# Edge norms, scatters, picks and quotient steps spread over the groups of a graph layer, and W2's block sums moved from GpSimd to VectorE

## The chip, the cores and the metric

The kernel runs on one core of one Trainium2 chip, as one program. The metric is the device time of one execution in microseconds, lower is better.

## What is computed

A graph layer on 10,000 nodes of 768 features with 2,500 edges, pre-normalised:

```python
h = maximum(layernorm(x), 0)
msg = relu(h[src]) + 1e-7
alpha = segment_softmax(msg * t, dst, N)          # per feature, over the edges of one target node
agg = segment_sum(msg * alpha, dst, N)
z = (agg + h) @ W1 + b1                           # 768 -> 1536
z = relu((z - bn_mean) * rsqrt(bn_var + 1e-5) * bn_gamma + bn_beta)
out = x + h + (z @ W2 + b2)                       # 1536 -> 768
```

## The kernel before

**Groups.** The nodes are taken in a sorted order in which those without incoming edges come first. They are worked off in 20 groups of 500 nodes (four tiles of 125 rows). Groups 15 to 19 hold the nodes that can have edges. A group g on TensorE is a *first product* (12 blocks of W1's columns, each in 18 matmuls of float16 high and low parts, in six steps i = 0 to 5 of two blocks) and a *second product* (14 *slots* of 18 matmuls, by a Strassen-like scheme of seven products for which sums of blocks of W2 and of the hidden values are formed). The rows of group g+1 are transposed on TensorE, in six jobs, between the slots of group g.

**Who does what in a group.** ScalarE (L766 to L819) normalises rows, applies the hidden layer's relu, and casts high parts. VectorE (L1057 to L1082) forms low parts and sums, takes the statistics of the next rows, and in each slot adds the product to `base` (`finish`, L1082). The PSUM bank of a slot is free for a later slot only after that. Slots 4, 6 and 8 share one bank, slots 5 and 7 another. GpSimd issues all indirect DMAs. Per group it does `rows_next` (the norm factors from the statistics, L408 to L414), `indices`, and `rows_move`: for tiles 0 and 1 after slots 7 and 8 the scatter of finished rows (L457), then, when SyncE has loaded the bias into `base` (L281), the gathering add of x (L419), the add of h (L426) and the gather of rows two groups ahead (L401); then the same for tiles 2 and 3. All engines work in the order of their own program.

**Groups 0 to 2: W2 and the sort.** In group 0, W2 passes through two buffers in six parts: load (L289), scaling on VectorE (L1103), high parts on ScalarE (L810, L811), low parts on VectorE (L1110, L1112), four subtractions on GpSimd (`weight_sums`, L472 to L478), their high part on ScalarE (L815) and low part on VectorE (L1117). Part i+2 is loaded when part i is done. `norm_tile(1, t)` stands between the `weight_sums` on GpSimd. In slots of group 0 to 2 VectorE counts, for each edge, those with a smaller target (`count`); `count_setup` in slot 6 of group 0 takes the targets in, in five loads through one buffer. In group 2 `place_edges` makes the positions, and GpSimd scatters the edges in 20 DMAs (`put_edges`, L533): 12 ahead of the scatter of tiles 2 and 3, 8 after `rows_move(2)`. In group 3 the sources come back sorted.

**Groups 3 to 14: edges.** In group g = 3 to 12 the rows of 250 edges (e = g - 3) are gathered (`edge_pair`, L545), their statistics taken on VectorE in slots 11 and 12 (`EDGE_SLOT`), the norm factors formed on GpSimd (`edge_norm`, between the moves of tiles 0, 1 and of tiles 2, 3), and the norm applied on ScalarE at the end of its group (L771). In group g+1 TensorE transposes them after step 0 (L655), and VectorE makes softmax and sums by scans in the steps and slots from step 3 on (`scan_stage`). Beside `edge_norm(0)`, `pick_rest` issues 20 DMAs (L562), ten before and ten after the moves of tiles 2 and 3 of group 3. They are needed in group 13.

**Groups 14 to 18, the tail.** The sums of group q = g+1 are loaded in two halves (`agg_get`, L350 to L355), each in three chunks, divided in 24 quotient steps on VectorE (L1024 to L1033), 12 for each half, and added to the transposed rows (L1041). A half's loads need the half's predecessor divided and x_low of the chunk done. `QUOTIENT_STEP` and `QUOTIENT_SLOT` say where each step stands: from step 3 of the group to slot 10. SyncE issues both halves, then the four bias loads.

Of the kernel before, what the change touches and what calls it, by code (L numbers as in the profile page):

```python
# [6 lines left out]
def gnn_layer(nc, x, src, dst, t_in, W1, b1, gamma, beta, mean, var, W2, b2, out):  # L7
    f32, f16, bf16 = mybir.dt.float32, mybir.dt.float16, mybir.dt.bfloat16
    i32, i16 = mybir.dt.int32, mybir.dt.int16
    ALU = mybir.AluOpType  # L10
# [4 lines left out]
    P = 128  # L15
# [70 lines left out]
    with ctx:  # L86
# [81 lines left out]
        dst_row = ebuf[0:R, 2500:3000].bitcast(i32)  # L168
# [22 lines left out]
        in_edges, in_dstrow, in_vecs, in_t = map(sem, ("in_edges", "in_dstrow", "in_vecs", "in_t"))  # L191
# [18 lines left out]
        w2b_scaled, w2b_high, w2b_low = sem("w2b_scaled"), sem("w2b_high"), sem("w2b_low")  # L210
# [54 lines left out]
        def _(sp):  # L265
# [16 lines left out]

            sp.wait_ge(abs_used, KC)
# [7 lines left out]

            sp.wait_ge(w2_ready, MH)
            for i in range(5):
                wait(sp, row_taken, i)
                sp.dma_start(dst_row, dst[GW * i:GW * (i + 1)].partition_broadcast(R)).then_inc(in_dstrow, 16)
# [50 lines left out]
            def agg_get(q):  # L346

                for p in range(2):
                    wait(sp, quot_step, 3 * (KC * (q - TAIL) + KH * p))
                    sp.dma_start(cutp[:, 0:PW], far_dram[bass.ds(GW * (q - TAIL) + PW * p, PW)].partition_broadcast(P)).then_inc(cut_in, 16)  # L350
                    for k in range(KH):
                        two, at = slice(2 * k, 2 * k + 2), bass.ds(GW * (q - TAIL) + PW * p, PW)
                        wait(sp, xl_ready, KC * q + KH * p + k - 2)
                        sp.dma_start(msg[:, two, :], agg_dram[two, :, at].rearrange("c p e -> p c e")).then_inc(agg_back[k], 16)
                        sp.dma_start(sums[:, two, :], sums_dram[two, :, at].rearrange("c p e -> p c e")).then_inc(agg_back[k], 16)  # L355

            agg_get(TAIL)
            bias_rows(TAIL - 1)
            with sp.Fori(TAIL + 1, NG) as q:
                agg_get(q)  # L360
                bias_rows(q - 1)
# [3 lines left out]
        def _(pool):  # L365
# [979 lines left out]
```

## Time and profile before

| | us |
|---|---|
| median of 3 runs | 2192.71 (2191.36 to 2194.45) |
| the profiled execution | 2186.86 |
| its span, first to last instruction | 2185.1 |
| TensorE busy in the span | 1897.0 (87%) |

Times in the rows below are counted from the first instruction of the profiled execution. In a list of waits each line is an engine's instruction, what it waited for, total us, times, longest us. In a table by stretches each line has the stretch and its length, then each engine's busy us with its instructions, the granted TensorE clock as a share of 2.4 GHz, and the DMA share. Group 0 begins at 80.4, group 1 at 233.3, group 3 at 417.0, group 5 at 658.0, group 8 at 963.1, group 14 at 1570.6, group 15 at 1676.6, group 19 at 2087.3.

### The profile page before, as it was taken

What the parts mean: (1) busy time and instruction counts of PE and PEld (TensorE: products, weight loads), DVE (VectorE), ACT (ScalarE), POOL (GpSimd) and SP (SyncE); (2) the same over time, 40 slices, a digit from 0 to 9 for tenths busy, and PEclk for the clock granted to TensorE, in tenths of its full rate; (3) what the DMA queues carried; (4) which work ended last, traced back from release to release, by engine and by line L of the source; (5) the groups of instructions that cost most, each with busy time, mean ns of one, the idle gap of its engine ahead of it and who ended that gap; (6) DMA issues with size and microseconds to landing.
All of it is one profiled execution on the core that took longest, in us unless ns stands there. A gap on an engine that the chain in (4) does not pass through costs nothing.

```text
span 2185.1 us, 28953 instructions
## 1 busy us (share of the span) xinstructions
PE 1897.0 (87%) x10101; PEld 1031.4 (47%) x10101; DVE 1320.8 (60%) x2442; ACT 658.8 (30%) x932; POOL 664.9 (30%) x889
## 2 busy tenths in 40 slices
PE   6646999949878989989898989898989998989897
PEld 5313454525344545445454545454544444545444
DVE  5784697414374756657474747475675757575842
ACT  3341314112234241514242333424231323222230
POOL 1452313262623233333323242323222221314120
PEclk9977999979989999999999999999999999999999
DMA  6511524435415344343526162534445352616140
GB/s 225 122 47 41 137 46 99 73 73 74 89 63 127 81 108 101 87 123 87 124 66 146 61 146 62 127 83 106 104 99 135 91 147 67 159 46 174 45 100 29
DMA packets 109095, 214.14 MB, mean 98 GB/s; under 512 B 29070, under 2 KB 63035, under 8 KB 109035
## 3 DMA queue, kind: packets, MB, share of 16 engines
q0 software_dynamic: 38720, 133.06, 26.6%
q1 hardware_dynamic: 70315, 80.30, 13.3%
q8 instruction: 36, 0.59, 0.1%
q14 instruction: 24, 0.20, 0.0%
HBM read 135.67 MB, written 46.88 MB: 84 GB/s over the span
## 4 chain that ended last, share of the span: by engine, by line
PE 58%; DMA 13%; DVE 11%; issue 8%; POOL 7%; ACT 2%; SPq 0%; POOLq 0%; DVEq 0%; ACTq 0%
PE pa L704 5%; PE pa L705 5%; PE pa L706 5%; PE ps L679 5%; PE ps L681 5%; PE ps L680 5%; DMA base<-L_gnn_b_dram 3%; DMA base<-x_dram,idx_x 3%; PE pq L679 3%; PE pq L680 3%; PE pq L681 3%; DMA base<-xin 3%; PE pc L679 3%; PE pc L681 2%; PE pc L680 2%
## 5 line engine op out<-in xcount | busy, mean ns | idle before, releaser
L704 PE MATMUL pa<-w2c,ops_all 128*128 128x384 f16 x960 | 324.9, 338 | 63.5 <-DVE base L1082 53.6
L1057 DVE TENSOR_TENSOR ops_all<-hid,ops_all 128x500 f16<-128x500 f32 x120 | 83.4, 695 | 418.4 <-ACT ops_all L797 418.4
L705 PE MATMUL pa<-w2c,ops_all 128*128 128x384 f16 x960 | 323.8, 337 | 0.0
L706 PE MATMUL pa<-w2c,ops_all 128*128 128x384 f16 x960 | 323.4, 337 | 0.0
L679 PE MATMUL ps<-xth,w1h 128*128 128x500 f16 x720 | 270.9, 376 | 0.0
L681 PE MATMUL ps<-xth,w1l 128*128 128x500 f16 x720 | 269.7, 375 | 0.0
L680 PE MATMUL ps<-xtl,w1h 128*128 128x500 f16 x720 | 269.5, 374 | 0.0
L457 POOL DMA_INDIRECT out_dram<-base,idx_s x80 | 83.2, 1039 | 463.3 <-DVE base L1082 446.9
L1069 DVE TENSOR_TENSOR ops_all<-hid,ops_all 128x1000 f16<-128x1000 f32 x120 | 145.6, 1213 | 115.7 <-ACT ops_all L802 111.1
L419 POOL DMA_INDIRECT base<-x_dram,idx_x x76 | 128.8, 1695 | 257.9 <-DMA base<-L_gnn_b_dram 239.1
L802 ACT ACTIVATE ops_all<-hid 128x1000 f16<-128x1000 f32 x120 | 124.3, 1036 | 227.5 <-DVE hid L1065 227.5
L643 PE MATMUL pst<-ident,xin 125*128 125x125 f32 x480 | 76.0, 284 | 114.2 <-ACT xin L766 60.1
L704 PEld LDWEIGHTS pa<-w2c,ops_all 128*128 128x128 f16 x960 | 96.8, 101 | 130.2 <-DVE base L1082 57.5
L793 ACT ACTIVATE hid<-ps,vcol 128x500 f32<-128x500 f32 x120 | 89.7, 760 | 223.2 <-PE ps L681 223.2
L1082 DVE SCALAR_TENSOR_TENSOR base<-pa,scol,base 128x384 f32<-128x384 f32 x160 | 96.9, 605 | 96.1 <-PE pa L706 92.8
L679 PE MATMUL pq<-xth,w1h 128*128 128x500 f16 x360 | 143.4, 398 | 4.0 <-ACT hid L793 4.0
L680 PE MATMUL pq<-xtl,w1h 128*128 128x500 f16 x360 | 142.6, 396 | 0.0
L681 PE MATMUL pq<-xth,w1l 128*128 128x500 f16 x360 | 141.9, 394 | 0.0
L679 PE MATMUL pc<-xth,w1h 128*128 128x500 f16 x360 | 135.0, 375 | 0.0
L408 POOL TENSOR_SCALAR ln<-mv 128x1 f32<-128x1 f32 x76 | 22.9, 302 | 367.3 <-DVE mv L993 365.1
L681 PE MATMUL pc<-xth,w1l 128*128 128x500 f16 x360 | 134.5, 374 | 0.0
L680 PE MATMUL pc<-xtl,w1h 128*128 128x500 f16 x360 | 134.4, 373 | 0.0
(242 smaller groups left out, 3733.5 us busy)
## 6 DMA issues: line engine op xcount, KB each, us to landing
base<-L_gnn_b_dram SPq DMA_DIRECT2D x80, 384.0 KB, 4.1
base<-xin POOLq DMA_DIRECT2D x80, 384.0 KB, 4.0
sums_scratch<-ebuf SPq DMA_DIRECT2D x30, 250.0 KB
agg_scratch<-ebuf SPq DMA_DIRECT2D x30, 250.0 KB, 2.9
ebuf<-agg_scratch SPq DMA_DIRECT2D x30, 250.0 KB, 4.4
ebuf<-sums_scratch SPq DMA_DIRECT2D x30, 250.0 KB, 5.1
w2c<-L_gnn_W_dram SPq DMA_DIRECT2D x6, 768.0 KB, 8.0
ops_all<-L_gnn_W_dram SPq DMA_DIRECT2D x3, 1536.0 KB, 19.3
```

Source lines behind the costliest of these rows:

```text
L419: pool.indirect_dma_start(base[:, t, :], None, x, bass.IndirectOffsetOnAxis(ap=index, axis=0), bounds_check=bound, oob_is_err=False, compu ...
L679: pe.matmul(o[:, 0:GW], w1h[:, k, col], xth[:, k, :], start=(k == 0), stop=False)
L680: pe.matmul(o[:, 0:GW], w1h[:, k, col], xtl[:, k, :], start=False, stop=False)
L681: mm = pe.matmul(o[:, 0:GW], w1l[:, k, col], xth[:, k, :], start=False, stop=(k == KC - 1))
L704: pe.matmul(o[:, 0:HALF], rows_h, w2c[:, 0, weights, m, :], start=(begins and m == 0), stop=False, skip_group_check=True)
L705: pe.matmul(o[:, 0:HALF], rows_h, w2c[:, 1, weights, m, :], start=False, stop=False, skip_group_check=True)
L706: mm = pe.matmul(o[:, 0:HALF], rows_l, w2c[:, 0, weights, m, :], start=False, stop=(m == MH - 1), skip_group_check=True)
L793: act.activation(hid[:, i % 2, half, :, :].rearrange("p r (q n) -> p r q n", q=2), (ps1[0], ps1[1], pq, pc)[(2 * i + half) % 4][:, 0:GW].r ...
L802: act.activation(ops[:, 0, 3:7, i, 0:PW], hid[:, i % 2, :, :, :].rearrange("p h r n -> p (h r) n"), ACT.Copy).then_inc(ops_high, 1)
L1057: dve.tensor_tensor(ops[:, 1, 0:2, i, 0:PW], h[:, :, 0, :], ops[:, 0, 0:2, i, 0:PW], ALU.subtract)
L1069: dve.tensor_tensor(ops[:, 1, 3:7, i, 0:PW], hid[:, i % 2, :, :, :].rearrange("p h r n -> p (h r) n"), ops[:, 0, 3:7, i, 0:PW], ALU.subtra ...
L1082: dve.scalar_tensor_tensor(cols, (pa[0], pa[1], pq, pc)[bank][:, 0:HALF], scol[:, 3:4], cols, ALU.mult, ALU.add).then_inc(fin_step, 1)
```

## The change

- **Edges.** The edge statistics stand in slots 3 and 5 in place of 11 and 12. `edge_norm` stands ahead of `rows_move` on GpSimd. What is given to `rows_move` as `beside` now comes after the scatters of tiles 2 and 3, ahead of their adds.
- **Scatters.** The edges of columns 0 to 11 get their positions in step 1 of group 2, and their 12 scatters stand ahead of `rows_move(2)`; 8 stand beside it.
- **Picks.** Five each beside `rows_move` of groups 3 to 6.
- **Targets.** They come through three buffers, three of them loaded during W2's parts, and are taken in in slots 2 to 6 of group 0.
- **W2.** ScalarE scales the parts, VectorE forms the sums.
- **Quotients.** In the tail the first half is divided in steps 0 to 4, the second in slots 3 to 11; group 14 keeps the old steps. SyncE loads a half of the sums, then the bias rows of tiles 2 and 3, then the other half, then the bias rows of tiles 0 and 1. The last transpose job of the tail moves from slot 11 to 12.
- TensorE's wait for `rank_ready` moves to the end of group 3.

```diff
-    TAIL_SLOT = (0, 1, 4, 7, 9, 11)
-    QUOTIENT_STEP = ((), (), (), (), (), (), (0,), (1,), (2, 3), (4, 5), (6, 7), (8, 9))
-    QUOTIENT_SLOT = ((10,), (11,), (), (12,), (13,), (14, 15), (16, 17), (18,), (19,), (20, 21), (22, 23), (), (), ())
+    TAIL_SLOT = (0, 1, 4, 7, 9, 12)
+    QUOTIENT_STEP = ((), (0, 1), (2,), (3, 4), (5,), (6,), (7,), (8, 9), (10,), (11,), (), ())
+    QUOTIENT_SLOT = ((), (), (), (12, 13), (), (14, 15), (16, 17), (), (18, 19), (), (20, 21), (22, 23), (), ())
+    FIRST_STEP = ((), (), (), (), (), (), (0,), (1,), (2, 3), (4, 5), (6, 7), (8, 9))
+    FIRST_SLOT = ((10,), (11,)) + QUOTIENT_SLOT[2:]
-    EDGE_SLOT = 11
+    EDGE_SLOT = (3, 5)
+    FIRST_EDGES = 12
+    PICKS = 5
...
+                if i == 1:
+                    for r in range(3):
+                        dst_in(r)
+            for r in range(3, 5):
+                dst_in(r)
...
+            agg_get(TAIL, 0)
+            agg_get(TAIL, 1)
+            bias_rows(TAIL - 1, (0, 1))
             with sp.Fori(TAIL + 1, NG) as q:
-                agg_get(q)
-                bias_rows(q - 1)
+                agg_get(q, 0)
+                bias_rows(q - 2, (2, 3))
+                agg_get(q, 1)
+                bias_rows(q - 1, (0, 1))
...
             def rows_move(g, more, beside=None):
                 for u in range(2):
-                    if beside is not None and u == 1:
-                        beside()
                     for t in (2 * u, 2 * u + 1):
                         wait_turn(pool, fin_step, SLOTS * g + TILE_DONE[t] + 1, pool_turn)
                         pool.indirect_dma_start(out, ...).then_inc(rows_out[t], 16)
+                    if beside is not None and u == 1:
+                        beside()
...
             for t in range(T):
-                weight_sums(t)
                 norm_tile(1, t, mv, ln, mv_ready, ln_step, T)
-            weight_sums(4)
-            weight_sums(5)
...
-            rows_move(2, 2, lambda: put_edges(0, 12))
-            put_edges(12, ET)
+            put_edges(0, FIRST_EDGES)
+            rows_move(2, 2, lambda: put_edges(FIRST_EDGES, ET))
...
-            rows_move(3, 2, beside_edges)
-            pick_rest(10, ET)
+            edge_norm(0)
+            rows_move(EDGE0, 2, lambda: pick_rest(0, PICKS))
+            for g in range(EDGE0 + 1, EDGE0 + ET // PICKS):
...
+                edge_norm(g - EDGE0)
+                rows_move(g, 2, lambda: pick_rest(PICKS * (g - EDGE0), PICKS * (g - EDGE0 + 1)))
...
-                rows_move(g, 2, lambda: edge_norm(g - EDGE0))
+                edge_norm(g - EDGE0)
+                rows_move(g, 2)
...
             def w2_blocks_high(i):
+                act.wait_ge(in_w2part[i % 2], 32 * (i // 2 + 1))
+                for s in range(2):
+                    ins = act.activation(part(i)[:, D * s:D * (s + 1)], part(i)[:, D * s:D * (s + 1)], ACT.Copy,
+                                         scale=v_w2[:, i + MH * s:i + MH * s + 1])
...
             def w2_part(i):
                 if i < MH:
-                    w2_blocks(i)
                     w2_blocks_low(i)
+                    weight_sums(i)
                 if i >= 1:
                     w2_sums_low(i - 1)
...
-                    if edges is not None and slot in (EDGE_SLOT, EDGE_SLOT + 1):
+                    if edges is not None and slot in EDGE_SLOT:
```

`weight_sums` on VectorE is the same four `tensor_tensor` as on GpSimd, each waiting for the one before it.

## Rows read from the trace of the kernel before

**Rows 1.** List of waits of TensorE, whole span.
```profile
PE pst L655 <- ACT hrow L771: 76.3, 10, 9.3
PE pst L643 <- ACT xin L766: 60.1, 3, 30.6
PE pa L704 <- DVE base L1082: 53.6, 13, 12.8
PE pst L643 <- issue: 20.6, 1, 20.6
PE pst L643 <- DVE xtl L1050: 17.8, 8, 4.8
```
**Rows 2.** Table by stretches: group 0; 1; 3 and 4; 5 to 13; second product of 8; 15 to 18.
```profile
80.40:233.30 152.90, 100.42 (x495) 51.76 (x493) 103.19 (x146) 48.26 (x61) 53.57 (x55) 0.82 0.18 55
233.30:325.20 91.90, 89.23 (x493) 48.35 (x492) 73.40 (x144) 27.48 (x40) 24.96 (x35) 1.00 0.36 85
417.00:658.00 241.00, 185.37 (x1001) 100.23 (x1000) 100.97 (x209) 60.32 (x88) 110.91 (x126) 0.89 0.42 80
658.00:1570.60 912.60, 837.68 (x4539) 455.32 (x4537) 559.51 (x1126) 306.62 (x433) 284.81 (x411) 0.95 0.41 101
1020.20:1063.30 43.10, 43.10 (x274) 26.97 (x272) 33.61 (x66) 9.84 (x15) 12.42 (x18) 1.00 0.30 82
1676.60:2087.30 410.70, 371.13 (x1969) 197.00 (x1968) 272.45 (x416) 111.06 (x160) 102.26 (x139) 0.95 0.43 109
```
**Rows 3.** Timeline of GpSimd, start of group 9 (first instruction at 1063.3).
```profile
1074.44 1.04 POOL L401 DMA_INDIRECT xin<-x_dram,idx_g  x1 [2.25 <-issue]
1078.95 0.23 POOL L414 TENSOR_SCALAR ln_e<-ln_e 128x1 f32<-128x1 f32 x1 [0.20 <-POOL ln_e L412]
```
**Rows 4.** Timelines of GpSimd and VectorE, second product of group 8, slots 3 and 4.
```profile
1027.66 0.21 POOL L408 TENSOR_SCALAR ln<-mv 128x1 f32<-128x1 f32 x1 [4.81 <-DVE mv L993]
1032.17 1.16 POOL L545 DMA_INDIRECT hrow<-x_dram,idx_e  x1 [1.01 <-POOL idx_e L541]
1034.50 0.62 DVE L1082 SCALAR_TENSOR_TENSOR base<-pc,scol,base 128x384 f32<-128x384 f32 x1
1037.69 0.62 DVE L1082 SCALAR_TENSOR_TENSOR base<-pa,scol,base 128x384 f32<-128x384 f32 x1
```
**Rows 5.** DMA issues between 1031 and 1040: KB each, us to landing.
```profile
hrow<-x_dram,idx_e POOLq DMA_INDIRECT x2, 4.6
```
**Rows 6.** Groups of instructions by form, whole span: busy us, mean ns, idle before.
```profile
L1028 DVE RECIPROCAL ebuf<-ebuf 128x250 f32<-128x250 f32 x30 | 51.4, 1714 | 0.7
L990 DVE BATCH_NORM_STATS2 bnraw_e<-hrow 128x6 f32<-128x384 f32 x20 | 11.2, 560 | 1.4
L1103 DVE TENSOR_SCALAR ebuf<-ebuf,vcol 128x768 f32<-128x768 f32 x12 | 9.6, 839 | 1.8 <-DMA ebuf<-L_gnn_W_dram 1.8
L1133 DVE CAST ebuf<-ebuf 125x500 int16<-125x500 int32 x5 | 3.1, 627 | 14.4 <-DMA ebuf<-dst_dram 14.4
L533 POOL DMA_INDIRECT sorted_scratch<-pair_i,pos_i x20 | 25.5, 1273 | 6.1 <-issue 6.1
L562 POOL DMA_INDIRECT pick_i<-rest_scratch,rank_i x20 | 26.2, 1311 | 6.4 <-issue 6.4
L472 POOL TENSOR_TENSOR ebuf<-ebuf 128x384 f32<-128x384 f32 x6 | 10.1, 1681 | 19.8 <-DVE w2c L1112 19.8
L810 ACT ACTIVATE w2c<-ebuf 128x768 f16<-128x768 f32 x6 | 5.1, 843 | 35.7 <-DVE ebuf L1103 35.7
```
**Rows 7.** Timeline of VectorE in group 0: one form, GpSimd idle, then GpSimd computing.
```profile
107.00 0.41 DVE L1060 TENSOR_TENSOR hid<-hid 128x250 f32<-128x250 f32 x1
116.97 1.21 DVE L1060 TENSOR_TENSOR hid<-hid 128x250 f32<-128x250 f32 x1
```
**Rows 8.** DMA issues between 120 and 166 (W2's parts): KB each, us to landing.
```profile
ebuf<-L_gnn_W_dram SPq DMA_DIRECT2D x8, 384.0 KB, 3.3
```
**Rows 9.** Timeline of VectorE, second product of group 15, slot 3.
```profile
1747.62 0.68 DVE L1024 SCALAR_TENSOR_TENSOR ebuf<-ebuf,cutp 128x500 f32<-128x500 f32 x1 [4.63 <-DMA ebuf<-sums_scratch]
```

More of the change, by code:

```diff
@@ L167, in gnn_layer @@
         dst_cols = ebuf[0:R, 1250:2500].bitcast(i16).rearrange("p (j q) -> p j q", j=ET)
-        dst_row = ebuf[0:R, 2500:3000].bitcast(i32)
+        dst_row = [hrow_flat[0:R, GW * i:GW * (i + 1)].bitcast(i32) for i in range(3)]
         tied = ebuf[0:R, 2500:2500 + R]
@@ L188, in gnn_layer @@
         pq, pc = pb("pq"), pb("pc")
-        in_edges, in_dstrow, in_vecs, in_t = map(sem, ("in_edges", "in_dstrow", "in_vecs", "in_t"))
+        in_edges, in_vecs, in_t = map(sem, ("in_edges", "in_vecs", "in_t"))
+        in_dstrow = [sem(f"in_dstrow_{i}") for i in range(3)]
         in_w1 = [sem(f"in_w1_{c}") for c in range(KC)]
@@ L735, in _ @@
             group(EDGE0, order=True)
+            pe.wait_ge(rank_ready, 1)
             group(EDGE0 + 1, edges=0)
@@ L1238, in scan_stage, with group @@
                     scan(e, i, 7, dve.tensor_tensor(carry[:, 2, two], msg[:, two, PW - 1], msg[:, two, PW - 1], ALU.max))
-            def group(g, tail=False, nxt=True, edges=None, scans=None, spill=None, sort=None):
+            def group(g, tail=False, nxt=True, edges=None, scans=None, spill=None, sort=None,
+                      steps=QUOTIENT_STEP, step_slots=QUOTIENT_SLOT):
                 head = sort == 0
@@ L1256, in group @@
                     if tail:
-                        for at in QUOTIENT_STEP[2 * i]:
+                        for at in steps[2 * i]:
                             quotient(g + 1, at)
@@ L1260, in group @@
                     if tail:
-                        for at in QUOTIENT_STEP[2 * i + 1]:
+                        for at in steps[2 * i + 1]:
                             quotient(g + 1, at)
@@ L1280, in group @@
                     if tail:
-                        for at in QUOTIENT_SLOT[slot]:
+                        for at in step_slots[slot]:
                             quotient(g + 1, at)
-                    if head and slot == COUNT_SLOT - 1:
-                        count_setup()
+                    if head and COUNT_SLOT - 5 <= slot < COUNT_SLOT:
+                        count_row(slot - COUNT_SLOT + 5)
                     if head and slot >= COUNT_SLOT:
@@ L1291, in group @@
                     if sort == 2 and slot == 2 * ET - (SLOTS - COUNT_SLOT + 2 * MH + SLOTS):
[L1292 to L1294 removed]
+                        place_edges(FIRST_EDGES, ET)
+                        rest_nodes()
+                    if edges is not None and slot in EDGE_SLOT:
+                        statistics(edges, EDGE_SLOT.index(slot), hrow, bnraw_e, mv_e, e_rows_in, e_bn_raw, e_mv_ready, 2)
                     if sort == 3 and slot == ORDER_SLOT:
@@ L1316, in _ @@
             group(EDGE_END, scans=NE - 1, spill=NE - 2, sort=4)
-            group(EDGE_END + 1, tail=True, spill=NE - 1)
+            group(EDGE_END + 1, tail=True, spill=NE - 1, steps=FIRST_STEP, step_slots=FIRST_SLOT)
             with dve.Fori(EDGE_END + 2, NG - 1) as g:
```

102 lines of the change are left out of this document (49 added, 53 removed).

## Prediction, made before the changed kernel was run

> **What bounds the kernel now.** The engine that the end hangs on is TensorE: its work must all be done, and the rest is what it waits and what a lower clock costs. So I read its list of waits first [rows 1], then the table by stretches [rows 2], then the timelines at the largest waits. The reader is to see four kinds of wait. (1) 76.3 us in ten waits for the normalised edge rows. (2) 60.1 us in three waits for normalised node rows (27 in group 0, 31 in group 3), and 20.6 in group 4 that ends the same chain, GpSimd's. (3) 53.6 us for VectorE's `finish`, 12.8 of them at once in group 0, the others in the tail and, at 2.7 and 2.4, in groups 1 and 2. (4) 17.8 us for VectorE's low parts of the rows, nearly all in the tail. The full price is higher: group 1 had clock 1.00, groups 5 to 13 had 0.95 [rows 2], since after each long wait the clock was at its half level, 1.2 GHz; 0.05 of 101 us is 5 us lost, or 10 us at half level.
>
> What would a group without waits take? The second product of group 8 took 43.1 us at clock 1.00 without an idle moment; group 1 had 89.2 us of TensorE work [rows 2], so the first product takes 46.1. Twelve transposes of edge rows add about 1.6. That makes 89.2 for a plain group and 90.8 for one with edges.
>
> **The change part by part.**
>
> *Edge norms, groups 5 to 13.* They took 912.6 us [rows 2], or 101.4 each, 10.6 over 90.8. In group 9 GpSimd issued its last gather of tiles 0 and 1 at 1074.4, 11.1 us into the group, and only then formed the edge factors, done at 1079.2 [rows 3]; ScalarE's norm and TensorE's transposes followed, 9.3 us late. With the statistics in slots 3 and 5 and `edge_norm` ahead of the moves, the factors are there some 15 us before the group ends. ScalarE then applies them behind its last exponent, about 3 us into the next group, 5 us before TensorE asks. So wait and clock loss both go: 9 x 10.6 = 95.4 us.
>
> What is late next? The edge rows' gather. It hangs on the fourth `mv` (1027.66) and was issued from 1032.17 on; with 4.6 us to landing [rows 4, 5] the first tile is there at 1036.8, the second near 1038.5. VectorE is at slot 3's `finish` at 1034.50 [rows 4]. Now it must wait there for 2.3 us, then spend 1.4 on the statistics (two of 0.56 [rows 6] and an aggregate), and at slot 5 another 1.4. Slot 4's `finish`, which was at 1037.69 [rows 4], comes near 1041; TensorE wants that bank for slot 6 at 1039. I work out a wait of 2 us at slot 6 and of 1.4 at slot 7's transposes, which need x_low of slot 6. So 3.4 us come back in each of the eight groups 5 to 12. Bounds: nothing (as VectorE had a slack of some 2 us by slot 7), and 5.1 (all that VectorE is late). With the clock falling in some groups (4 us at half clock cost 2) I take 4.2: 34 us. In groups 5 to 7 the five picks, 1.31 us each with 0.3 between them [rows 6], stand between the scatters and adds of tiles 2 and 3: 8 us, of which the bias load covers 5. ScalarE then meets its first row norm 5 us late; I take 2.5 us for each, 7 in sum. Net: 95 - 34 - 7 = 54 us gained.
>
> GpSimd's queue: behind `edge_norm`, which now waits for slot 5, stand the scatters of slots 7 and 8, 6 us later. They are not reached. SyncE's order is the old one here.
>
> *Groups 3 and 4* took 241.0 [rows 2]. Twenty scatters of edges, 1.27 + 0.3 each [rows 6], stood in the GpSimd chain that group 3 waited for. Twelve now fill GpSimd's idle time ahead of slot 7 of group 2 (19 us). The other eight cost 12.6 us in a chain which otherwise would end just in time. I reckon the second row norm at 52.7 us into group 3 instead of at 76, so that TensorE waits 6.8 + 2 for the clock, and 3 us among the slots: group 3 at 101. The twenty picks leave group 4's chain but for five, in front of adds that waited for the bias anyway: group 4 at 90.8 + 4.2 = 95. Gain 241 - 196 = 45. Bounds 30 and 58.
>
> *Group 0* took 152.9 [rows 2]. The five loads of targets through one buffer cost VectorE 14.4 us [rows 6] in slot 6, of which TensorE waited 12.8, with 1.9 for the clock. Three are now loaded during W2's parts and two behind slots 2 and 3, so 14.7 go. The W2 parts: VectorE loses twelve scalings (9.6 us [rows 6]) and gains 24 subtractions of 384 columns. One of 250 takes 0.41 without GpSimd computing [rows 7], so 384 take about 0.6: 14 us in all; ScalarE gains twelve of 0.84 [rows 6]. But the chain decides: end of a part's sums, load 3.3 to 3.9 [rows 8], scaling 1.7, high parts 1.35, low parts 1.5, four subtractions 2.4, low part of the earlier sums 1.8, so 12.8 us a part. Before, a part took 12.2 to 12.5. So the parts don't come faster. The start does: with the first two parts loaded ahead, I reckon the last part done 5 us earlier. First row: GpSimd's L472 took 1.68 us [rows 6], and beside it VectorE's L1060 took 1.21 in place of 0.41 [rows 7]; that is the part of VectorE's time that comes back. Gain 20 us, bounds 8 and 26.
>
> The Trainium skill (SBUF — State Buffer, section "SBUF: two separate sides") says that a VectorE instruction with two SBUF inputs and a GpSimd instruction lock each other out of a shared pair of ports. The rows agree for the sums. By the same page GpSimd's descriptors wait behind some of VectorE's instructions, which speaks against scatters laid beside the counting; that is rival D.
>
> *The tail, groups 15 to 18* took 410.7 [rows 2], 102.7 each. In slot 3 VectorE waited 4.63 us for sums [rows 9], since the second half's load waited for the first to be divided, in slot 1. A reciprocal takes 1.71 [rows 6]. With the first half done in step 4, the second is requested after x_low of slot 0. I put VectorE at slot 3 some 1.6 us before the data; this leaves TensorE 0.4 + 1.7 us of waits: 91.3. With collisions of the loads with the adds of tiles 0 and 1 I take 92.0. In steps 1 and 2 VectorE then holds 8.3 and 8.7 us of work against 7.7 of TensorE's; that lag is gone by step 5. Gain 410.7 - 368 = 43. Bounds 28 (half the waits stay) and 50. Group 14 keeps its late data: 1 us. Moving the wait for `rank_ready` and the last transpose job: nothing, both are covered by full slots.
>
> *Sum:* 54 + 45 + 20 + 43 + 1 = 163. The profiled execution took 2186.9, so 2024. The median of the runs, 2192.7, is 5.8 above it; I add that: **2030 us**.
>
> **The rivals.**
> - B, *full cover*: VectorE's slack swallows the wait in slots 3 and 5, and the picks too. For it: VectorE was idle for 16 us at this group's start and no more than 34 of 43 us busy in the second product [rows 2]. Against it: slots 3 to 6 are just where it was behind. 2030 - 41 = 1989.
> - C, *VectorE or the GpSimd chain as the new bound*: a group of 91 us leaves ScalarE's first row norm (33 us in) ahead of GpSimd's factors (37), and a lag that a wait of 8 us used to wipe out now adds up. For it: the chain of tiles 0 to 3 is as long as before, about 50 us after slot 10. It would give back 5 us in each of 10 edge groups and 3 in four tail groups: 2092.
> - D, *descriptors behind VectorE*: beside counting, a scatter takes 1.9 in place of 1.27 us and twelve overrun slot 7 by 8 us, which the chain hands on to group 3: 2038. The 1.27 was measured beside lighter work. [...]
> - E, *the change doesn't do what it says for W2*: VectorE in the middle of the loop makes a part take 14 us, and group 0 gains only 8: 2042.
> - F, *slower*: the gather of the edge rows lands so late that VectorE, in order, stands in slot 3 with ten later `finish`es behind it, and GpSimd's scatters behind `edge_norm`; the whole rows' chain starts late, so the next `mv` and the next gather too. It costs a group what the landing is beyond slot 3, in ten groups. To eat 163 us it must be over 16 us more than reckoned, a landing near 1055 in place of 1037. Nothing shown is near: 2200.
>
> **How the numbers follow.** Forecast 0.44, B 0.15, C 0.21, D 0.09, E 0.08, F 0.03. The time is the forecast's, 2030. Adding the lower bounds of all parts gives about 1985, the upper ones near 2085; the range 1985 to 2088 leaves out F, most of the upper half of C, and a little of B. All cases but F are far more than 0.2% (4 us, about what a measurement of this kernel can tell from no change) below 2192.7: faster 0.97, same 0.005, slower 0.025.
>
> **What would show it.** Groups 5 to 12 of 94 to 98 us; no wait for L771; instead TensorE waits of 1 to 3 us at slots 6 and 7 for `finish` or x_low. One wait of 5 to 10 us for L766 in group 3, none in group 4. Group 0 near 133 us without a wait for targets. Tail groups of 91 to 93. Wrong would be: edge groups above 99 (C), waits for L771 that stay, W2 parts over 13.5 us apart (E), or `finish` waits of over 5 us in the tail.

## The result, and the profile after

The changed kernel took 2020.1 us (median of three runs, 2016.7 to 2020.2) where the kernel before took 2192.7: a ratio of 0.921, 95% interval 0.919 to 0.923. The forecast was 2030. The profiled execution took 2016.7 us, with a span of 2014.9 us and a mean granted clock of 0.975; before, these were 2186.9, 2185.1 and 0.942.

The profile is read here in the order of the prediction. First comes the list of waits of TensorE, changed kernel, whole span (engine, what it was about to do, what it waited for: us in total, times, longest), against [rows 1]:

```profile
PE pa L704 <- DVE base L1093: 47.7, 18, 6.2
PE pst L643 <- ACT xin L766: 42.4, 3, 29.9
...
PE pa L704 <- DVE w2c L1132: 11.6, 1, 11.6
PE pst L643 <- DVE xtl L1061: 5.8, 3, 4.7
```

The 76.3 us for edge rows are gone, and so are the 20.6 that ended the chain in group 4. `finish` (L1093, before L1082) is still waited for, but in 18 waits of at most 6.2 us, where one of before took 12.8. In group 0 a wait for W2's low parts has stayed: 11.6 us, where it was 8.6.

The table by stretches of the changed kernel (from and to, length, busy time of TensorE, its weight loads, VectorE, ScalarE and GpSimd, granted clock, DMA share, GB/s): group 0; 1; 3 and 4; 5 to 13; second product of 8; 15 to 18, against [rows 2]:

```profile
81.10:217.20 136.10, 94.64 (x495) 50.43 (x493) 97.02 (x158) 58.73 (x73) 21.04 (x31) 0.84 0.19 57
217.20:310.50 93.30, 90.63 (x493) 48.81 (x492) 73.32 (x143) 27.36 (x40) 25.67 (x35) 0.98 0.36 85
402.30:602.30 200.00, 185.11 (x1002) 100.38 (x1000) 100.74 (x209) 61.36 (x89) 81.35 (x107) 0.96 0.50 96
602.30:1444.80 842.50, 821.34 (x4539) 449.79 (x4537) 557.98 (x1126) 302.51 (x432) 308.24 (x419) 0.99 0.45 109
936.70:982.00 45.30, 43.26 (x274) 26.93 (x272) 34.61 (x69) 10.94 (x16) 15.52 (x26) 1.00 0.28 78
1549.80:1917.00 367.20, 357.77 (x1971) 193.09 (x1969) 271.89 (x416) 110.28 (x160) 102.30 (x140) 1.00 0.48 121
```

Group 0 went from 152.9 to 136.1 us, groups 3 and 4 from 241.0 to 200.0, 5 to 13 from 912.6 to 842.5, 15 to 18 from 410.7 to 367.2. The gains are 16.8 + 41.0 + 70.1 + 43.5 = 171.4 us. Group 14 added 1.0, group 1 gave back 1.4 (its wait was 2.67 us as before, but its clock 0.98 in place of 1.00), group 0 began 0.7 later, and the span became 170.2 us shorter. The fifth row is the place where some of it was returned: the second product of group 8 was 43.1 us and is now 45.3.

What is late there shows in the timelines of VectorE and GpSimd of the changed kernel (start us, us, what, idle before and releaser), against [rows 3, 4]:

```profile
952.59 0.56 DVE L1001 BATCH_NORM_STATS2 bnraw_e<-hrow 128x6 f32<-128x384 f32 x1 [1.71 <-DMA hrow<-x_dram,idx_e]
953.88 0.62 DVE L1093 SCALAR_TENSOR_TENSOR base<-pc,scol,base 128x384 f32<-128x384 f32 x1
957.07 0.62 DVE L1093 SCALAR_TENSOR_TENSOR base<-pa,scol,base 128x384 f32<-128x384 f32 x1
962.30 0.23 POOL L428 TENSOR_SCALAR ln_e<-ln_e 128x1 f32<-128x1 f32 x1 [0.20 <-POOL ln_e L426]
```

TensorE's timeline at slot 6:

```profile
957.75 0.34 PE L704 MATMUL pa<-w2c,ops_all 128*128 128x384 f16 x1 [2.04 <-DVE base L1093]
```

DMA issues between 935 and 985 (KB each, us to landing), against [rows 5]:

```profile
hrow<-x_dram,idx_e POOLq DMA_INDIRECT x2, 4.7
```

The edge factors are ready at 962.5, 19.5 us before the group ends at 982.0; before, they came 15.9 us after their group's end (1079.2 against 1063.3, [rows 3]). The price: VectorE stands 1.71 us in slot 3 for the edge rows, slot 4's `finish` comes at 957.07, and TensorE waits 2.04 us at slot 6 for that bank. There is no wait at slot 7. In the tail VectorE's wait for sums in slot 3 of group 15, 4.63 us [rows 9], is gone (0.14 left).

### The profile page after: what moved, and what is told of

The parts are those of the page before. It is cut to its first block, busy times and chain, and to the rows that moved or that the text cites. A ratio compares the mean times of both kernels' runs of the same rounds, so it can differ in the third digit from the quotient of the medians.

```text
span 2014.9 us, 28714 instructions
## 1 busy us (share of the span) xinstructions
PE 1860.8 (92%) x10101; PEld 1020.8 (51%) x10101; DVE 1313.5 (65%) x2459; ACT 665.4 (33%) x944; POOL 640.7 (32%) x865
## 4 chain that ended last, share of the span: by engine, by line
PE 48%; DMA 15%; DVE 15%; issue 11%; POOL 7%; ACT 4%; POOLq 0%; SPq 0%; DVEq 0%; ACTq 0%
PE pa L704 4%; PE pa L705 4%; PE pa L706 4%; PE ps L679 4%; PE ps L680 4%; PE ps L681 4%; DMA base<-xin 3%; DMA base<-x_dram,idx_x 3%; DMA base<-L_gnn_b_dram 3%; DMA out_dram<-base,idx_s 2%; DMA hrow<-x_dram,idx_e 2%; PE pq L679 2%; PE pc L679 2%; PE pc L681 2%; PE pc L680 2%
## 5 line engine op out<-in xcount | busy, mean ns | idle before, releaser
L704 PE MATMUL pa<-w2c,ops_all 128*128 128x384 f16 x960 | 320.4, 334 | 59.2 <-DVE base L1093 47.7
L705 PE MATMUL pa<-w2c,ops_all 128*128 128x384 f16 x960 | 319.9, 333 | 0.0
L706 PE MATMUL pa<-w2c,ops_all 128*128 128x384 f16 x960 | 319.7, 333 | 0.0
L469 POOL DMA_INDIRECT out_dram<-base,idx_s x80 | 89.4, 1118 | 328.9 <-DVE base L1093 314.3
L1093 DVE SCALAR_TENSOR_TENSOR base<-pa,scol,base 128x384 f32<-128x384 f32 x160 | 98.0, 612 | 106.0 <-PE pa L706 102.8
L704 PEld LDWEIGHTS pa<-w2c,ops_all 128*128 128x128 f16 x960 | 95.8, 100 | 125.4 <-DVE base L1093 52.7
L679 PE MATMUL pq<-xth,w1h 128*128 128x500 f16 x360 | 134.9, 375 | 0.0
L681 PE MATMUL pq<-xth,w1l 128*128 128x500 f16 x360 | 134.3, 373 | 0.0
L680 PE MATMUL pq<-xtl,w1h 128*128 128x500 f16 x360 | 134.3, 373 | 0.0
L706 PEld LDWEIGHTS pa<-w2c,ops_all 128*128 128x128 f16 x960 | 95.8, 100 | 66.0 <-issue 6.1
```

The lines of the kernel that those rows point to most:

```text
L469: pool.indirect_dma_start(out, bass.IndirectOffsetOnAxis(ap=idx_s[:, t:t + 1], axis=0), base[:, t, :], None, bounds_check=bound, oob_is_er ...
L679: pe.matmul(o[:, 0:GW], w1h[:, k, col], xth[:, k, :], start=(k == 0), stop=False)
L680: pe.matmul(o[:, 0:GW], w1h[:, k, col], xtl[:, k, :], start=False, stop=False)
L681: mm = pe.matmul(o[:, 0:GW], w1l[:, k, col], xth[:, k, :], start=False, stop=(k == KC - 1))
L704: pe.matmul(o[:, 0:HALF], rows_h, w2c[:, 0, weights, m, :], start=(begins and m == 0), stop=False, skip_group_check=True)
L705: pe.matmul(o[:, 0:HALF], rows_h, w2c[:, 1, weights, m, :], start=False, stop=False, skip_group_check=True)
```

## Experiments

All ratios are to the kernel before, measured on the same chip; the changed kernel's 0.9207 (0.9186 to 0.9228) gives the place from which a part is counted (0.001 is 2.2 us). A difference of less than some 6 us between two of these kernels is not clear of the intervals. The length of one stretch can also differ by several us between two traces of the same code: groups 5 to 13 took 842.5 us in the trace of the changed kernel, and 844.6 to 850.8 in those of experiments 2, 3, 4, 7, 8, 10 and 11, which change nothing in them.

**1. Edge norms back.** All else as changed.

```diff
-    EDGE_SLOT = (3, 5)
+    EDGE_SLOT = (11, 12)
 def rows_move(g, more, beside=None, norms=None):
     for u in range(2):
+        if norms is not None and u == 1:
+            norms()                      # edge_norm(g - EDGE0), no longer ahead of rows_move
```

> The changed kernel with one part undone: the statistics of the edge rows stand again at VectorE's slots 11 and 12, and GpSimd's edge factors again ahead of the scatters of tiles 2 and 3; everything else stays as changed. Theory (the forecast's step on groups 5 to 13): the stall that the late edge rows made comes back in each of the nine groups and partly in groups 3 and 4, so 60 to 75 us longer than the changed kernel's 2020, near 2085; groups 8 to 12 are 100 to 102 us long where they are 92.6 with the change. Rival (the gain of these groups came from the picks and puts being spread, or from GpSimd's order of scatters): at most 30 us longer, under 2050, and groups 8 to 12 stay under 96 us.

Measured: 0.9467 (0.9453 to 0.9482), so 57 us longer. The list of waits of TensorE in this kernel, and below it groups 3 and 4 and 5 to 13:

```profile
PE pst L654 <- ACT hrow L770: 72.2, 10, 9.4
```

Its table by stretches:

```profile
400.50:592.40 191.90, 182.31 (x1001) 99.33 (x1000) 100.90 (x209) 60.78 (x88) 78.76 (x99) 0.98 0.52 100
592.40:1499.50 907.10, 837.83 (x4538) 455.57 (x4537) 559.45 (x1126) 306.41 (x433) 306.85 (x426) 0.96 0.42 101
```

The ten waits for edge rows are back and groups 5 to 13 cost 64.6 us more. Groups 3 and 4, though, are 8 us *shorter* than in the changed kernel: there the early place does harm, which the theory had wrong. The rival (at most 30 us longer) falls.

**2. Tail back:** `QUOTIENT_STEP`, `QUOTIENT_SLOT`, `TAIL_SLOT` and SyncE's `agg_get` of the kernel before, in the changed kernel.

> The changed kernel with the tail alone undone: quotient steps, transposes of the last chunk (slot 11) and SyncE's order of loads as in the kernel before. Theory: groups 15 to 18 are 102 to 103 us again in place of 91.8, which is 44 us in all, so near 2064; nothing ahead of group 14 moves. Rival (the tail gained because the edge groups leave it in a better state, or the clock): under 25 us, below 2045.

Measured: 0.94 (0.9386 to 0.9415), 42 us longer; groups 15 to 18:

```profile
1552.40:1962.80 410.40, 370.62 (x1970) 196.85 (x1968) 272.33 (x416) 111.06 (x160) 103.38 (x140) 0.95 0.43 109
```

410.4 against 410.7 before and 367.2 changed: the tail's gain is its own.

**3. W2's sums back on GpSimd,** the scaling on VectorE; targets as changed.

```diff
-                ins = act.activation(part(i)[...], part(i)[...], ACT.Copy, scale=v_w2[...])
+                ins = dve.tensor_scalar(part(i)[...], part(i)[...], v_w2[...], None, ALU.mult)
...
             for t in range(T):
+                weight_sums(t)           # four pool.tensor_tensor, in place of dve.tensor_tensor
                 norm_tile(1, t, mv, ln, mv_ready, ln_step, T)
+            weight_sums(4)
+            weight_sums(5)
```

> The changed kernel with the sums of W2's blocks again on GpSimd and the scaling again on VectorE; the loads of the edge targets stay spread. Theory (forecast: the W2 part starts earlier and each part costs the same, 12.8 against 12.2 to 12.5 us): group 0 is 4 to 6 us longer, near 2025, and the wait for the normalized rows at the end of group 0's first product stays between 25 and 35 us. Rival 1 (the move does nothing, its gain is given back by VectorE's own work): within 2 us of 2020. Rival 2 (GpSimd's sums hold up its factors for group 1 and its gathers, which the trace of before hid under other waits): 10 us longer or more, above 2030.

Measured: 0.9208 (0.9194 to 0.9222), no difference by the ratios, where 4 to 6 us were expected. Its group 0 in the table by stretches:

```profile
80.40:217.20 136.80, 97.10 (x494) 50.72 (x492) 103.27 (x146) 48.28 (x61) 53.87 (x55) 0.84 0.19 56
```

Timelines of VectorE (the last instruction on W2's parts four, five and six) and of TensorE (its second wait, which ends with the fifth):

```profile
159.89 1.76 DVE L1134 TENSOR_TENSOR w2c<-ebuf,w2c 128x1536 f16<-128x1536 f32 x1 [0.27 <-ACT w2c L832]
171.76 2.42 DVE L1134 TENSOR_TENSOR w2c<-ebuf,w2c 128x1536 f16<-128x1536 f32 x1 [0.27 <-ACT w2c L832]
178.74 1.76 DVE L1134 TENSOR_TENSOR w2c<-ebuf,w2c 128x1536 f16<-128x1536 f32 x1 [4.55 <-ACT w2c L832]
174.33 0.48 PE L719 MATMUL pa<-w2c,ops_all 128*128 128x384 f16 x1 [9.23 <-DVE w2c L1134]
```

Parts five and six, and the same wait, in the changed kernel:

```profile
171.75 3.42 DVE L1132 TENSOR_TENSOR w2c<-ebuf,w2c 128x1536 f16<-128x1536 f32 x2
173.64 0.48 PE L704 MATMUL pa<-w2c,ops_all 128*128 128x384 f16 x1 [11.57 <-DVE w2c L1132]
```

The change's move to VectorE does what it says: the last part is done at 175.2 in place of 180.5. But TensorE resumes with the *fifth*, and that one starts its last instruction at 171.75 with the one order and at 171.76 with the other. The first product that ends earlier only makes this wait longer. Rival 1 holds.

**4. Targets through one buffer again:** the five loads wait for `w2_ready` = 6 and for each other, and VectorE copies them all in slot 6.

> The changed kernel with the edge targets loaded again through one buffer, five loads one after the other behind the whole of W2, and copied by VectorE all at slot 6 of group 0. Theory (forecast's term of 14.7 us): the second product of group 0 is 13 to 16 us longer, all of it one run of waits of TensorE for VectorE around slots 6 to 9, so near 2035. Rival (part of it is hidden now that the W2 parts end 5.7 us earlier): 5 to 10 us, 2025 to 2030.

Measured: 0.9274 (0.926 to 0.9289), 15 us longer, as the theory has it. The wait that comes back, in TensorE's timeline:

```profile
210.74 0.50 PE L698 MATMUL pa<-w2c,ops_all 128*128 128x384 f16 x1 [12.52 <-DVE base L1087]
```

**5. Edge statistics later:** `EDGE_SLOT = (5, 7)` in place of `(3, 5)`, nothing else.

> The changed kernel with one pair of numbers changed: the statistics of the two tiles of edge rows stand at VectorE's slots 5 and 7 in place of 3 and 5. Theory: the wait of 2.0 us that TensorE has at slot 6 of groups 8 to 12 (3 to 4.6 us in 5 to 7) comes from VectorE standing 1.7 to 1.8 us at slot 3 for the landing of the edge rows and then taking 1.2 us for their statistics ahead of the result that frees the bank of slot 6; both now lie behind that result, so the wait goes: groups 8 to 12 are 90.2 to 90.8 us long in place of 92.6, and the whole is 12 to 20 us shorter than the changed kernel, 2000 to 2008. Rival 1 (VectorE's slots are full, so the same wait comes back at slots 7 to 9): within 3 us of the changed kernel. Rival 2 (GpSimd's edge factors, now about 3 us later, hold up its scatters and the gathers behind them): a wait for normalized rows in the next first product, 8 us longer or more.

Measured: 0.9044 (0.9028 to 0.906), 36 us shorter than the changed kernel, about twice what was expected. Table by stretches: groups 3 and 4; 5 to 13; second product of 8:

```profile
402.00:593.10 191.10, 182.73 (x1002) 99.70 (x1000) 101.12 (x209) 61.35 (x89) 81.83 (x107) 0.97 0.52 101
593.10:1414.10 821.00, 814.72 (x4538) 447.77 (x4537) 557.97 (x1126) 302.61 (x432) 314.24 (x418) 1.00 0.46 112
916.40:959.50 43.10, 43.10 (x275) 26.97 (x273) 35.11 (x70) 10.96 (x16) 15.25 (x26) 1.00 0.30 81
```

VectorE's timeline, slot 4's `finish` in group 8:

```profile
934.40 0.62 DVE L1093 SCALAR_TENSOR_TENSOR base<-pa,scol,base 128x384 f32<-128x384 f32 x1
```

Slot 4's `finish` starts 18.0 us into the second product in place of 20.4 (957.07 - 936.7), the statistics come behind it (the first at 936.4, without a wait), and TensorE has no idle moment there. Groups 5 to 13 gain 21.5 us, as the theory has it, and groups 3 and 4 another 8.9, which it had left out. In group 3 of the changed kernel the edge rows land later, and VectorE stood 8.3 us for them in slot 3, with TensorE 3.8 behind it (experiment 1 had the same 8 us):

```profile
480.28 0.56 DVE L1001 BATCH_NORM_STATS2 bnraw_e<-hrow 128x6 f32<-128x384 f32 x1 [8.26 <-DMA hrow<-x_dram,idx_e]
```

That makes 30 of the 31.7 us between the two spans. The ratios differ by 36 us; the 4 us beyond the spans are not in these two traces.

**6. Picks behind the moves.** `pick_rest` called behind the gathers of tiles 2 and 3 in place of behind their scatters.

> The changed kernel with GpSimd's five picks of each of groups 3 to 7 behind all the moves of rows of their group, in place of behind the scatters of tiles 2 and 3. Theory: the picks cost TensorE 1.0, 3.0 and 5.3 us in groups 5, 6 and 7 (93.6, 95.6, 97.9 us long against 92.6) because the gathers behind them come late; with the picks behind the gathers these groups are 92.5 to 93 us long, 8 to 10 us shorter in all, near 2011. Rival (the five picks then stand ahead of GpSimd's factors for the next group and make these late instead): within 2 us of the changed kernel or slower, with waits for normalized rows or for VectorE in groups 4 to 8.

Measured: 0.9278 (0.9262 to 0.9294), 16 us *longer*. The expectation fell, its rival held. Table by stretches, groups 5 to 7, changed kernel, then with the picks behind:

```profile
602.30:889.40 287.10, 276.27 (x1515) 150.72 (x1513) 186.22 (x375) 100.99 (x145) 118.18 (x154) 0.98 0.45 108
```

```profile
602.60:900.00 297.40, 279.78 (x1514) 151.48 (x1513) 186.44 (x375) 101.13 (x145) 117.22 (x153) 0.97 0.43 104
```

The picks now stand ahead of GpSimd's factors for the next rows. In group 5 it forms the first of them 40.3 us into the group in place of 38.1, and TensorE waits for normalised rows in groups 5 to 7 (0.7, 0.7 and 1.7 us), which it does not in the changed kernel. Its waits for `finish` there grow too: 3.0, 3.3 and 4.6 us become 4.5, 4.3 and 5.8. How the 10.3 us divide between the two isn't shown.

**7. Bias loads first.** SyncE's stores of remaining nodes, ends and far column between the bias loads of tiles 0, 1 and those of tiles 2, 3 of group 2.

> The changed kernel with SyncE's order changed in one place: its small stores of the sorting (the remaining nodes, the ends, the far column) stand behind the first two bias loads of group 2 in place of ahead of them. Theory: these stores hold the bias loads of tiles 0 and 1, which land 12.7 us after the scatter of tile 0 has landed (6 us is usual), and everything that GpSimd does in groups 2 and 3 follows from them; so the adds of group 3's rows come 6 to 9 us earlier, the 10.0 us wait for normalized rows in group 3 falls to 0 to 4 us, and the whole is 6 to 12 us shorter, 2008 to 2014. Rival (the scatters and GpSimd's puts, 8 to 10 us from issue to landing in place of 3, are what makes them late, or the eight puts behind the scatters of tiles 2 and 3): within 2 us, and group 3 keeps a wait of 8 us or more.

Measured: 0.9193 (0.9173 to 0.9214), 3 us shorter, within the uncertainty. In its profile group 3 is 99.4 us in place of 108.4, with a wait for normalised rows of 5.2 us in place of 10.0. DMA issues around the stores, changed kernel (383 to 402) and then this one (392 to 410):

```profile
base<-L_gnn_b_dram SPq DMA_DIRECT2D x2, 384.0 KB, 11.1
out_dram<-base,idx_s POOLq DMA_INDIRECT x2, 9.3
```

```profile
base<-xin POOLq DMA_DIRECT2D x2, 384.0 KB, 8.5
base<-L_gnn_b_dram SPq DMA_DIRECT2D x1, 384.0 KB, 4.7
```

The bias loads recover (11.1 to 4.7 us), and so do the scatters (9.3 to 3.7 in 383 to 402); the transfers that now run beside the stores are slow instead (`base<-xin` takes 8.5 us, where one in group 8 took 4.3). So the stores are what holds the bias loads, but the lead is mostly used up: GpSimd's first add comes 14.2 us earlier than in the changed kernel (392.5 against 406.7), the first gather behind it 8.0 and the second 4.5. In experiment 12 with the same edit group 3 waited 10.2 us again, and the other kernels without this edit, experiment 9's apart, wait 6.7 to 11.1 there, so what this order is worth stays open.

**8. Norms before W2's parts:** `norm_rows(1, i - 4)` ahead of ScalarE's work on W2 in group 0.

> The changed kernel with ScalarE's normalization of group 1's tiles 0 and 1 ahead of its work on W2's parts 3 and 4 in place of behind it. Theory: the 29.9 us that TensorE waits for these rows at the end of group 0's first product are no gate, since the second product waits again for W2's fifth part (resuming at 173.6 us); the first wait becomes shorter by some 10 us, the second longer by as much, and the time stays within 2 us of the changed kernel, group 0 at 135 to 137 us. Rival (the rows are the gate and W2's parts would be in time): 8 to 12 us shorter.

Measured: 0.9199 (0.9178 to 0.922), no difference from the changed kernel. TensorE's waits in its group 0:

```profile
148.03 1.10 PE L643 MATMUL pst<-ident,xin 125*128 125x125 f32 x4 [19.49 <-ACT xin L766]
161.16 0.48 PE L704 MATMUL pa<-w2c,ops_all 128*128 128x384 f16 x1 [9.15 <-DVE w2c L1132]
173.73 0.48 PE L704 MATMUL pa<-w2c,ops_all 128*128 128x384 f16 x1 [11.46 <-DVE w2c L1132]
```

29.9 became 19.5, and the 10 us came back as a wait for W2's fourth part: the longest wait of the list was no gate.

**9. Puts and picks back:** twelve puts ahead of the scatters of tiles 2 and 3 of group 2 and eight behind its moves; ten picks and ten more in the same places of group 3. (The expectation counts 25, 13 and 15 of them; the kernel has 20 puts and 20 picks, [rows 6].)

> The changed kernel with its handling of puts and picks undone: all 25 puts behind the whole placement (twelve ahead of the scatters of tiles 2 and 3 of group 2, thirteen behind its moves), and all 25 picks in group 3 (ten ahead of its scatters of tiles 2 and 3, fifteen behind its moves), with the edge statistics and factors left where the change puts them. The other parts undone one at a time gave back 57, 43, 15 and 0 us of the 173; theory: what is missing lies here, so 45 to 75 us longer than the changed kernel, 2065 to 2095, all of it in groups 3 and 4, while groups 5 to 7 come down to the 92.6 us of group 8. Rival (the parts overlap, and the 57 us of the early edge statistics hold the gain of groups 3 and 4 too): at most 25 us longer.

Measured: 0.9388 (0.9373 to 0.9403), 40 us longer, a little under the theory and clear of the rival. Table by stretches, groups 3 and 4, then 5 to 7:

```profile
404.30:646.00 241.70, 187.11 (x1003) 101.15 (x1001) 101.20 (x209) 61.12 (x89) 112.74 (x134) 0.88 0.43 80
646.00:922.60 276.60, 271.79 (x1514) 149.18 (x1513) 186.51 (x375) 101.60 (x145) 98.37 (x138) 1.00 0.45 111
```

The wait in group 3, in TensorE's timeline:

```profile
480.97 1.10 PE L646 MATMUL pst<-ident,xin 125*128 125x125 f32 x4 [30.89 <-ACT xin L769]
```

Groups 3 and 4 are back at 241.7. Groups 5 to 7, without picks, are 10.5 us shorter than with them: that is what the spread picks cost. (In this trace groups 8 to 13 were 7.9 us longer than in the changed kernel's, 563.3 against 555.4, though their code is the same: two of their waits for `finish` were 3.5 and 3.7 us in place of 2.)

**10. W2's sums first.** In group 0, on both engines:

```diff
 def w2_part(i):                          # VectorE
+    if i >= 1:
+        w2_sums_low(i - 1)
     if i < MH:
         w2_blocks_low(i)
         weight_sums(i)
-    if i >= 1:
-        w2_sums_low(i - 1)
...                                       # ScalarE
+    if i >= 2:
+        w2_sums_high(i - 2)
     w2_blocks_high(i - 1)
-    if i >= 2:
-        w2_sums_high(i - 2)
```

> The changed kernel with one order turned round in group 0, on ScalarE and on VectorE: the sums of W2's part i-1 are rounded and their remainders formed ahead of the work on part i, in place of behind it. Theory: W2's parts are 12.7 us apart because the last instruction on part i-1, which frees its buffer for the load of part i+1, stands behind all work on part i, which itself waits for its load (4.0 us of load, 1.9 scaling, 1.4 rounding, 1.5 remainder, 2.3 sums, 1.8 remainder of the sums, one after the other); with the order turned the load runs beside the other part's work, the parts come 8.5 to 10.5 us apart, the fifth is ready by 150 to 163 us in place of 173.5, group 0 is 115 to 127 us long in place of 136, and the whole is 9 to 20 us shorter than the changed kernel's 2017 to 2020. Rival (ScalarE and VectorE are full in this stretch with the hidden layer of group 0, or TensorE's pace sets the parts): parts stay 12 us or more apart and the time within 3 us.

Measured: 0.9126 (0.9107 to 0.9145), 18 us shorter than the changed kernel, as expected. The parts now come 7.7 to 10.0 us apart, and TensorE resumes with the fifth at 155.5 in place of 173.6. One turn of the loop in the changed kernel (timeline of VectorE, SyncE's queue and ScalarE), then group 0 with the order turned round (table by stretches):

```profile
133.33 1.75 DVE L1132 TENSOR_TENSOR w2c<-ebuf,w2c 128x1536 f16<-128x1536 f32 x1
135.10 12.87 SPq L300 DMA_DIRECT2D ebuf<-L_gnn_W_dram  x3
139.08 1.76 ACT L815 ACTIVATE ebuf<-ebuf,vcol 128x768 f32<-128x768 f32 x2 [4.94 <-DMA ebuf<-L_gnn_W_dram]
142.16 0.96 DVE L1113 TENSOR_TENSOR w2c<-ebuf,w2c 128x768 f16<-128x768 f32 x1 [3.61 <-ACT w2c L822]
145.87 1.75 DVE L1132 TENSOR_TENSOR w2c<-ebuf,w2c 128x1536 f16<-128x1536 f32 x1
```

```profile
81.40:199.10 117.70, 94.26 (x494) 50.09 (x493) 96.86 (x158) 58.86 (x73) 23.06 (x31) 0.90 0.22 66
```

In the first fence each row waits for the one above it, but for the last, which stands behind VectorE's subtractions on the part just loaded (the SyncE row merges three issues of loads). One buffer is free at 135.1 and filled at 139.1, and the other is free 12.5 us after the first. While the load runs, no engine works on W2: two buffers, and no overlap. Turned round, the loop gave group 0 18.4 us, where the move of the sums from one engine to the other had given nothing.

**11. Quotient steps of the tail later:** steps 12 to 17 in slots 5 to 7 in place of 3 to 6, `TAIL_SLOT` = (0, 1, 4, 8, 10, 12).

> The changed kernel with the quotient steps 12 to 15 of the tail moved from VectorE's slots 3 and 5 to 5 and 6, steps 16 and 17 to slot 7, and the transposes of chunks 3 and 4 one slot later to match. Theory (the same as for the edge statistics: what VectorE does ahead of the result of slot 4 is what TensorE waits for at slot 6): the wait of 2.1 to 2.5 us at slot 6 of groups 15 to 18 goes, these are 89.3 to 90 us long in place of 91.8, and the whole is 6 to 11 us shorter than the changed kernel. Rival: the wait moves to slots 8 to 10, where the steps now stand closer, and the time stays within 3 us.

Measured: 0.9177 (0.9156 to 0.9197), 7 us shorter by the ratios, though the intervals just touch; that is inside what the theory said, but it came by another way. Table by stretches, group 14 and groups 15 to 18:

```profile
1444.10:1541.60 97.50, 92.15 (x495) 49.17 (x493) 71.46 (x111) 27.81 (x40) 26.48 (x36) 0.96 0.50 126
1541.60:1905.10 363.50, 358.37 (x1970) 192.85 (x1969) 270.71 (x416) 110.35 (x160) 103.69 (x140) 1.00 0.49 122
```

A new wait, in TensorE's timeline of group 15:

```profile
1601.35 0.65 PE L643 MATMUL pst<-ident,xin 125*128 125x125 f32 x4 [1.43 <-DVE xtl L1061]
```

The wait at slot 6 is gone, but waits of 1.2 to 1.5 us for the transposes' low parts took its place in groups 15 to 17, so these four groups gain 3.7 us and not 7 to 10. Another 7.5 are group 14 (105.0 before this edit). "The change" says that group 14 keeps the old steps. It does so for the first half alone: from slot 2 on it has the slots of the other tail groups, and this edit moves them too. In the changed kernel its wait at slot 6 was 6.2 us; with the later steps there is none.

**12. Four edits together** (5, 7, 10 and 11):

> Four of the tried edits together on the changed kernel: edge statistics at slots 5 and 7, the sums of W2's part ahead of the next part, the first two bias loads of group 2 ahead of SyncE's stores, and the tail's quotient steps later. One at a time they stood at 0.9044, 0.9126, 0.9193 and 0.9177 of the kernel before, where the changed kernel stood at 0.9207. Theory (they lie in different groups, so they add up): 0.892 of the kernel before, 1950 to 1960 us, with group 0 at 116 to 119 us, groups 8 to 12 at 90.4 and 15 to 18 near 91. Rival (the shorter stretches meet another limit, or the clock's dips, which cost about 2 us each wherever a wait of over 2 us stood, were counted twice): 1962 to 1980 us.

Measured: 1955.4 us, 0.892 (0.8907 to 0.8933). The sum of the four gains was 0.892 too. That they agree to the third digit is luck in part, as the intervals are up to 0.002 to either side. Group 0, and 5 to 13:

```profile
81.70:199.40 117.70, 94.92 (x494) 50.30 (x493) 96.82 (x158) 58.85 (x73) 23.76 (x31) 0.90 0.22 65
575.20:1398.10 822.90, 815.02 (x4537) 447.69 (x4536) 557.31 (x1126) 302.18 (x432) 306.74 (x418) 1.00 0.47 112
```

Groups 15 to 18 took 364.0 us. This is the fastest version, by the ratios 63 us below the changed kernel.

## Why the prediction was right, and where not

The forecast of 2030 was 10 us too slow. That is not because each term was right: the terms erred to both sides. Edges brought 16 us more than forecast, groups 3 and 4 and group 0 together 7 less, and the closeness of the sum is luck to that extent.

- *Edge norms, groups 5 to 13:* forecast 54 us, measured 70.1 (62 to 68 by the seven other traces with the same code there). The gross gain of 95.4 was right (experiment 5 shows these groups at 90.4 us, the forecast's base was 90.8). Too large was what comes back: 4.2 us in each of eight groups, where groups 8 to 12, which have no picks, took 93.0 us each, 2.2 over 90.8. They were to take 94 to 98; only groups 6 and 7 did, and group 11 with its lower clock. The step that failed is the second wait, of 1.4 us at slot 7's transposes, which never came, and the allowance of 0.8 for the clock, of which among groups 8 to 12 only group 11 used any (1.9); the wait at slot 6 was reckoned at 2 and measured at 2.04. Too small was the price of the picks: 7 us forecast, 10.5 by experiment 9.
- *Groups 3 and 4:* forecast 45, measured 41.0. Group 4 came at 91.6 us against 95; group 3 at 108.4 against 101. Mis-sized was the 3 us among the slots: the edge rows of group 3 land later than in the others, so that the step worked out for the later groups (VectorE stands for the landing) costs more here, 8.3 us on VectorE and 3.8 on TensorE. The wait for L766, 10.0 us, lay at the upper end of the 5 to 10 that were named. Experiment 9 shows the puts and picks to be the cause of the gain: put back, they bring 241.7.
- *Group 0:* forecast 20, measured 16.8. The targets' 14.7 measured 15 (experiment 4). The 5 us for W2's earlier start measured nothing (experiment 3): the last part was indeed ready 5.3 us earlier, as worked out, but TensorE waits for the fifth, and a part on VectorE takes 12.7 us where GpSimd's took 11.9 (experiment 3, 159.89 and 171.76; in the changed kernel 159.05 and 171.75), which uses up the earlier start by then. The step that failed is to read the gain from the last part and not from the one at which TensorE resumes. The price of a part, 12.8 us, was right.
- *Tail:* forecast 43, measured 43.5, and 42 undone. The waits reckoned at 2.1 us in all are one of 2.1 to 2.5 at slot 6. *Group 14:* 1 us, as forecast.
- *The median* was taken as 5.8 us above the profiled execution; it was 3.5.
- *The range:* by the bounds that the prediction names, the gains add up to 115 at the least and 223 at the most, which is 2078 and 1970 us, and not "about 1985" and "near 2085". The result lies inside either range.

Undone one at a time, the parts give back 57, 42, 0, 15 and 40 us (experiments 1 to 4 and 9), 154 in sum against 172.6 for all at once. Two places account for such a difference. Without the early edge norms groups 3 and 4 get 8.1 us shorter (experiment 1), and the 10.5 us that the picks cost groups 5 to 7 are counted against them in experiment 9, while under the old waits for edge rows they cost nothing (in experiment 1 these three groups, with picks, took 296.5 us, and 305.1 in the kernel before, without). Together that is 18.6, but the exact fit proves little: single stretches differ by as much as 8 us between traces of the same code, and why those three groups came out 8.6 us *shorter* with picks than before isn't shown.

The rivals: B (full cover) wasn't what the change did. Its time was within reach, but by another placement and not by slack in slots 3 and 5: experiment 5 is at 1981. C (a new bound in the chain of GpSimd) didn't come: the edge groups have no wait for normalised rows. D (puts held up beside VectorE's counting, 1.9 us each) fell; no run shows 1.9. Groups of GpSimd's instructions by form, changed kernel, 366 to 385, with the twelve puts that stand beside the counting (busy us, mean ns; idle before):

```profile
L531 POOL DMA_INDIRECT sorted_scratch<-pair_i,pos_i x12 | 14.4, 1204 | 3.7 <-issue 3.4 <-POOL idx_g L461 0.3
```

They took 1.20 us each, against 1.27 in [rows 6]. The section of the Trainium skill that the prediction names (SBUF — State Buffer, section "SBUF: two separate sides") gave no ground for D: it lets descriptors wait behind VectorE's two-port modes, and takes the form of `tensor_scalar` that also writes an accumulator out of these. The prediction took the counting for an instruction that descriptors wait behind; it is of the form taken out, so the 1.20 us agree with the section and do not test its rule.

Group 0 bears on the other rule. VectorE lost twelve scalings there (9.6 us [rows 6]) and got 24 subtractions of 0.56 us, 3.8 us more in sum, and yet was busy 6.2 us less (97.02 against 103.19 in [rows 2]; with W2's part of the change undone, in experiment 3, 103.27). So its other work had taken some 10 us longer beside GpSimd's subtractions. The same section of the Trainium skill says that a VectorE instruction with two SBUF inputs and a GpSimd instruction that reads SBUF shut each other out; this trace agrees.

E was right in that the move doesn't help W2, and wrong in its price: a part took 12.7 us and not 14, and group 0 gained 16.8 and not 8. F didn't come.

## What to carry to other kernels

Of a loop that fills buffers, follow one buffer round before you move work between engines: if the instruction that frees it stands behind work on the next part, two buffers act as one, and the order is worth more (18 us here) than the engine (nothing). Work that waits for a DMA on an in-order engine belongs behind the results that another engine waits for: a difference of two slots in its place was worth 36 us. And a gain must be read at the wait that ends last; the longest wait in the list (29.9 us) could be cut by 10 without any effect.

## What was not expected of the hardware

A wait of TensorE of 2 to 3 us was sometimes followed by a lower granted clock and sometimes not. Groups 11 and 12 of the changed kernel have the same work and waits of 2.15 and 2.00 us (table by stretches):

```profile
1167.30:1261.80 94.50, 92.35 (x507) 50.35 (x505) 62.26 (x125) 33.76 (x49) 32.41 (x47) 0.98 0.44 109
1261.80:1354.40 92.60, 90.60 (x506) 49.75 (x505) 62.19 (x125) 33.69 (x49) 32.88 (x46) 1.00 0.46 111
```

The one whose clock fell is 1.9 us longer, 1.75 of it as busy time of TensorE. So a stall of 2 us costs 2 or 4, and taking it away can be worth more than its length; in experiment 5, whose waits there are 1.8 us at most, the clock of groups 5 to 13 was 1.00 throughout. The length of the wait doesn't decide it alone: group 5 of the changed kernel waited 2.96 us and kept 1.00, and a wait of 2.67 us in group 1 left 1.00 in the kernel before and 0.98 in the changed one. What decides isn't shown.

And a few small stores slow the transfers beside them: while one of 9.8 KB and three of 0.5 KB, of single elements, went out from 384.4 us on, the scatters of rows took 9.3 us to land in place of 3.1 and a bias load 11.1 in place of 4.8 (medians in the window of group 8). Moved by one place in the queue (experiment 7), they slowed other transfers instead.
